# Row transposes two tiles ahead go first in each routed tile, and the split expert weights are stored by one transfer from ScalarE's queue

## The chip, the cores and the metric

The kernel runs on one core of one Trainium2 chip. The metric is device time in microseconds (us) of one execution; lower is better. The engines are TensorE (PE; its weight loads are listed as PEld), VectorE (DVE), ScalarE (ACT), GpSimd (POOL) and SyncE (SP), which only issues transfers. Names with a q (SPq, ACTq, PEldq) are instructions that the sequencer of an engine handles itself: DMA issues, register work, semaphore waits.

## The reference

A gated cross-attention block and then a mixture-of-experts block, on 16 batches of 256 tokens of width 512 (4096 tokens). Cut to what matters here, the second block on the normalised tokens `x`:

```python
logits = x @ gate_w.T                       # E = 8 experts
routing_weights, selected = jax.lax.top_k(jax.nn.softmax(logits), 2)     # normalised to sum 1
out = silu(x @ shared_gate.T) * (x @ shared_up.T) @ shared_down.T        # shared expert, width 704
g = einsum('nh,eih->nei', x, expert_gate)   # routed experts, width 352
u = einsum('nh,eih->nei', x, expert_up)
y = einsum('nei,ehi->neh', silu(g) * u, expert_down)
out = out + einsum('neh,ne->nh', y, combine)
return x1 + tanh(g_ffn) * out
```

The kernel computes only the two chosen experts of a token: the tokens are sorted by expert into tiles of 128 rows, gathered, computed and added to the output.

## The kernel before

Three stages follow one another on the core. `scores_stage` and `mix_stage` (0 to about 489 us of the profile) are the attention block and are not touched. `ffn_stage` is the rest. Every matmul operand of large size is kept as a high part (rounded to the fp32r format by ScalarE) and a low part (the remainder, by VectorE), and products are made with both parts.

`ffn_stage` has two parts.

**The shared part** (about 489 to 779 us) runs over `NS = 96` steps, `RS = 6` for each of the 16 batches. A step n does the up and gate products of one 128-wide slice of the shared expert (`up_shared`, line 1438), `silu_shared` and `high_shared` on ScalarE, `h_shared` and `low_shared` on VectorE, and two steps later `down_shared` (line 1450). In some of its steps it also prepares the weights of the routed experts, in 42 chunks (`NM`), one every second step. Chunk m is a piece of an expert's weight matrix: SyncE loads it (`load_raw`, step 2m+1), ScalarE makes its high part (`chunk_high_of`, line 1134, step 2m+5), VectorE its low part (`chunk_low_of`, line 1321, same step). The first 14 (`KEPT`) stay in `ring`, the SBUF buffer of weights. For the other 28 both parts go to two staging buffers in turn, `halves` and the space of `ht_split`, and from there to DRAM (`store_split`, line 1056, step 2m+6: two transfers, of up to 352 KB each). `chunk_high_of(m + 2)` takes the same staging buffer and so waits for the landing of the store of chunk m (`split_store`). SyncE's queue holds, in program order, also the activations of the next batch but one (`load_xt`, 2 x 512 KB, step r = 0), and at r = 4 the stores of the finished output (`store_acc`) and, after these have landed, the loads of the next (`load_acc`); it waits for each in turn.

**The routed part** (about 779 us to the end) runs over `NJ = 71` tiles. In iteration j of the loop TensorE does `up_routed(j + 1)` (16 matmuls), two register look-ups for tile j+2 (`look_up`: the buffer of its expert's weights, and how much of the weight loading it needs), `turn_h(j)` (3 transposes of the activations `h` into `h_ps`), `turn_x(j + 2)` (4 transposes of the gathered rows `xg` into `x_ps`) and `down_routed(j - 1)` (6 matmuls). ScalarE does `silu_routed(j + 1)`, `ht_high_of(j)`, `xe_high_of(j + 2)`, `y_of(j - 1)`; VectorE `h_routed(j + 1)`, `ht_low_of(j)`, `xe_low_of(j + 2)`. GpSimd alternates `fetch(i)` (indirect gather of the rows of tile i, line 1405) and `scatter(i - 4)` (indirect accumulate of a finished tile into the output, line 1415). A scatter waits until the one before it has landed, since two of them may add to the same row. SyncE meanwhile loads the weights of experts 2 to 7 into `ring`, in pieces of 640 KB, one at a time.

The waits that bind the two parts to each other and to their buffers, word for word:

```python
act.wait_ge(split_store[m % 2], 32 * ((m - KEPT) // 2))         # chunk_high_of
pe.wait_ge(xe_low, j + 1)                                       # up_routed
wait_alone(pe, ex_loaded, needed, passed)                       # up_routed
wait_alone(pool, scattered[1 - k], 16 * ((j + 1) // 2), passed) # scatter
```

Of the kernel before, what the change touches and what calls it, by code (L numbers as in the profile page):

```python
# [918 lines left out]
def ffn_stage(nc, io, keep):  # L919
    ctx = ExitStack()  # L920
    with ctx:
# [92 lines left out]
        def store_step(m):  # L1014
            return 2 * m + 6
# [16 lines left out]
        @block.sync  # L1032
        def _(sp):
            def load_xt(b):
                wait(sp, gu_made, RS * (b - 1))
                for q in range(2):
                    sp.dma_start(xt[:, b % 2, q, :, :].bitcast(F32), io["xt_row"](2 * b + q)).then_inc(xt_loaded[b % 2], 16)

            def load_acc(b, q):
                wait(sp, acc_store[q], 16 * b)  # L1040
                sp.dma_start(acc[:, q, :], io["x1_row"](2 * b + q)).then_inc(acc_loaded[q], 16)

            def store_acc(b, q):
                sp.wait_ge(acc_ready, 2 * b + q + 1)
                sp.dma_start(io["out_row"](2 * b + q), acc[:, q, :]).then_inc(acc_store[q], 16)

            def load_raw(m):
                raw, x, c, _, _ = chunk(m)
                wait(sp, chunk_low, m - 1)
                sp.dma_start(raw, chunk_in_dram(io, x, c)).then_inc(raw_loaded[m % 2], 16)  # L1050

            def store_split(m):
                _, x, c, *halves = chunk(m)
                sp.wait_ge(chunk_low, m + 1)
                for p, part in enumerate(halves):
                    sp.dma_start(io["expert_split"](p, x, c), part.bitcast(F32)).then_inc(split_store[m % 2], 16)

            for s in keep["x1_store"] + keep["xn_store"] + keep["xt_store"]:
                sp.wait_ge(s, 16 * B)
            sp.sem_inc(ex_loaded, 16)  # L1060
            load_xt(0)
            load_xt(1)
            for q in range(2):
                load_acc(0, q)
            for n in range(NS + RS):
                b, r, _ = of_step(n)
                if r == 0 and 1 <= b < B - 1:
                    load_xt(b + 1)
                for m in range(NM):
                    if load_step(m) == n:  # L1070
                        load_raw(m)
                    if store_step(m) == n and m >= KEPT:
                        store_split(m)
                if r == 4 and b >= 1:
                    for q in range(2):
                        store_acc(b - 1, q)
                    if b < B:
                        for q in range(2):
                            load_acc(b, q)

            for k in range(2):
                sp.wait_ge(split_store[k], 16 * (NM - KEPT))
            for x in range(2, E):
                if x < 4:
                    sp.wait_ge(down_made, NS)
                else:

                    last = sp.value_load(ends[0:1, x - 4:x - 3], min_val=NS, max_val=NS + NJ)
                    sp.wait_ge(down_made, last)
                at = buffer_start(x)  # L1090
                done = 16 + 16 * PIECES * (x - 2)
                width = (EXW - 2 * DIM) // (PIECES - 1)
                for i in range(PIECES - 1):
                    sp.dma_start(ring[:, at + i * width:at + (i + 1) * width].bitcast(F32),
                                 io["expert_piece"](x, i * width, width)).then_inc(ex_loaded, 16)
                    sp.wait_ge(ex_loaded, done + 16 * (i + 1))
                sp.dma_start(ring[0:TAIL, at + EXW - 2 * DIM:at + EXW].bitcast(F32),
                             io["expert_tail"](x)).then_inc(ex_loaded, 16)
                sp.wait_ge(ex_loaded, done + 16 * PIECES)

        @block.scalar
        def _(act):
# [26 lines left out]
            def chunk_high_of(m):  # L1129
                raw, _, _, high, _ = chunk(m)  # L1130
                act.wait_ge(raw_loaded[m % 2], 16 * (m // 2 + 1))
                if m >= KEPT + 2:
                    act.wait_ge(split_store[m % 2], 32 * ((m - KEPT) // 2))
                act.activation(high, raw, ACT.Copy, scale=ALPHA).then_inc(chunk_high, 1)

            for n in range(NS):
                silu_shared(n)
                high_shared(n)
                if n == 2:
                    exponentials()  # L1140
                for m in range(NM):
                    if chunk_step(m) == n:
                        chunk_high_of(m)
# [22 lines left out]
                               scale=slots[:, j, 1:2].bitcast(F32)).then_inc(y_ready, 1)  # L1166

            for k in range(2):
                act.wait_ge(split_store[k], 16 * (NM - KEPT))
            xe_high_of(0, 0)  # L1170
            xe_high_of(1, 1)
            silu_routed(0, 0)
            for j in range(NJ):
                k = j % 2
                if j + 1 < NJ:
                    silu_routed(j + 1, 1 - k)
                ht_high_of(j, k)
                if j + 2 < NJ:
                    xe_high_of(j + 2, k)
                if j >= 1:  # L1180
                    y_of(j - 1, 1 - k)
            y_of(NJ - 1, (NJ - 1) % 2)
# [2 lines left out]
        def _(dve):  # L1185
# [171 lines left out]
            for j in range(NJ):  # L1357
                k = j % 2
                if j + 1 < NJ:
                    h_routed(j + 1, 1 - k)  # L1360
                ht_low_of(j, k)
                if j + 2 < NJ:
                    xe_low_of(j + 2, k)

        @block.gpsimd
        def _(pool):
# [60 lines left out]
        def _(pe):  # L1427
# [61 lines left out]
            def buffer(j):  # L1489
                return pe.value_load(experts[0:1, 1, j:j + 1], min_val=0, max_val=3)  # L1490

            held = {}

            def look_up(j):
                held[j] = buffer(j), pe.value_load(experts[0:1, 2, j:j + 1], min_val=16, max_val=16 + 16 * PIECES * (E - 2))

            def up_routed(j, k):
                r, needed = held[j]
                pe.wait_ge(xe_low, j + 1)
                if j == 1:  # L1500
                    pe.wait_ge(acc_ready, 2 * (B - 1))
                else:
                    pe.wait_ge(h_ready, NS + j - 1 if j else NS)
                wait_alone(pe, ex_loaded, needed, passed)
                for c in range(KC):
                    for p in range(2):
                        for side in range(2):
                            at = part_start(p, c) + side * INT
                            mm = pe.matmul(gu_routed(k, side), xt[:, k, 0, p, c * P:(c + 1) * P],  # L1509
                                           ring[:, bass.ds(r * EXW + at, INT)], start=(c == 0 and p == 0),  # L1510
                                           stop=(c == KC - 1 and p == 1))
                mm.then_inc(gu_made, 1)

            def down_routed(j, k):
                r, _ = held.pop(j)
                pe.wait_ge(ht_low, j + 1)
                if j < 2:
                    pe.wait_ge(acc_ready, 2 * B)
                else:
                    pe.wait_ge(y_ready, j - 1)  # L1520
                for c in range(IC):
                    rows = chunk_shape(KC + c)[0]
                    for p in range(2):
                        mm = pe.matmul(y_routed(k), ht[0:rows, k, p, c * P:(c + 1) * P],  # L1524
                                       ring[0:rows, bass.ds(r * EXW + part_start(p, KC + c), DIM)],
                                       start=(c == 0 and p == 0), stop=(c == IC - 1 and p == 1))
                mm.then_inc(down_made, 1)

            pe.wait_ge(h_pad, 1)
            pe.wait_ge(chunk_low, NM)  # L1530
            look_up(0)
            look_up(1)
            up_routed(0, 0)
            for j in range(NJ):
                k = j % 2
                if j + 1 < NJ:
                    up_routed(j + 1, 1 - k)
                if j + 2 < NJ:
                    look_up(j + 2)
                turn_h(j, k)  # L1540
                if j + 2 < NJ:
                    turn_x(j + 2, k)
                if j >= 1:
                    down_routed(j - 1, 1 - k)
            down_routed(NJ - 1, (NJ - 1) % 2)
# [2 lines left out]
def build(nc, a, out):  # L1548
# [20 lines left out]
    def expert_split(p, x, c):  # L1569
# [2 lines left out]
        at = part_start(p, c)  # L1572
        return scratch["expert_s"][x, 0:rows, at:at + width]

    def shared_split(p, n):

        (rows, width), (first, at) = shared_shape(n), shared_part(p, n)
# [2 lines left out]
    def shared_chunk(n):  # L1580
# [22 lines left out]
        "out_row": lambda t: out_tiles[t], "out_pad": out_tiles[NT], "out_rows": out,  # L1603
        "xn_rows": scratch["xn_s"], "xn_pad": xn_tiles[NT],
        "table": scratch["table_s"].rearrange("(p j) o -> p j o", p=P), "table_cells": scratch["table_s"],
        "expert_split": expert_split, "shared_split": shared_split, "shared_chunk": shared_chunk,
        "shared_whole": scratch["shared_s"],
        "expert_piece": lambda x, at, n: scratch["expert_s"][x, :, at:at + n],
        "expert_tail": lambda x: scratch["expert_s"][x, 0:TAIL, EXW - 2 * DIM:EXW],
# [80 lines left out]
```

## Time and profile before

| | |
|---|---|
| three runs | 1235.0, 1238.09, 1242.79 us; median 1238.09 |
| profiled execution, its own time | 1241.13 us |
| its span, first to last instruction | 1239.2 us |
| mean granted TensorE clock | 0.942 of full |
| PE busy (share of the span) | 1081.4 us (87%) |
| DVE / ACT / POOL busy | 611.9 / 500.9 / 575.0 us |
| moved by DMA | 251.58 MB, mean 203 GB/s |

The span leaves out 1.9 us of the profiled execution's own time. PE is busy most of the time, but its busy share says little about one stage: the sections below look at stretches. A row of a timeline gives start, duration, engine, line, operation, destination and source, how many instructions it merges, and in brackets how long the engine had been idle before it and what ended that.

### The profile page before, as it was taken

What the parts mean: (1) busy time and instruction counts of PE and PEld (TensorE: products, weight loads), DVE (VectorE), ACT (ScalarE), POOL (GpSimd) and SP (SyncE); (2) the same over time, 40 slices, a digit from 0 to 9 for tenths busy, and PEclk for the clock granted to TensorE, in tenths of its full rate; (3) what the DMA queues carried; (4) which work ended last, traced back from release to release, by engine and by line L of the source; (5) the groups of instructions that cost most, each with busy time, mean ns of one, the idle gap of its engine ahead of it and who ended that gap; (6) DMA issues with size and microseconds to landing.
All of it is one profiled execution on the core that took longest, in us unless ns stands there. A gap on an engine that the chain in (4) does not pass through costs nothing.

```text
span 1239.2 us, 21252 instructions
## 1 busy us (share of the span) xinstructions
PE 1081.4 (87%) x6586; PEld 956.2 (77%) x6586; DVE 611.9 (49%) x1170; ACT 500.9 (40%) x953; POOL 575.0 (46%) x531
## 2 busy tenths in 40 slices
PE   6999996999999996999889898888888888888883
PEld 5999985898988885889878787766776776677772
DVE  7766655776777775665444444322222322233221
ACT  3444444555455553434334333233333333333331
POOL 7898844666566650077730000144444443444442
PEclk7999998888899878999999898999999999999997
DMA  9988848676566646366777777588776867454543
GB/s 363 328 300 300 307 150 314 236 267 221 199 210 218 220 170 224 132 185 206 233 255 250 267 234 246 161 204 201 186 174 141 197 144 191 88 90 85 97 86 43
DMA packets 102956, 251.58 MB, mean 203 GB/s; under 512 B 13632, under 2 KB 22336, under 8 KB 102112
## 3 DMA queue, kind: packets, MB, share of 16 engines
q1 hardware_dynamic: 73568, 178.24, 42.5%
q0 software_dynamic: 24704, 63.93, 23.0%
q10 hardware_dynamic: 4608, 8.39, 1.8%
q8 instruction: 49, 0.80, 0.3%
q14 instruction: 27, 0.22, 0.1%
HBM read 146.30 MB, written 104.21 MB: 202 GB/s over the span
## 4 chain that ended last, share of the span: by engine, by line
PE 43%; DMA 17%; DVE 10%; issue 8%; ACT 4%; SPq 2%; POOL 1%; DVEq 0%; ACTq 0%; POOLq 0%
PE mm_ps L1509 13%; PE mm_ps L1524 7%; PE mm_ps L1438 6%; PE y_ps L903 5%; DMA out_dram<-pair,slots 4%; DMA c_in<-ctx_dram 3%; DMA expert_s<-halves 3%; DMA expert_s<-ht_split 3%; PE mm_ps L1450 3%; PE h_ps L1486 2%; PE x_ps L1465 2%; DMA pair<-xn_s,slots 2%; DMA out_dram<-acc 2%; PE u_ps L861 2%; PE o_ps L876 2%
## 5 line engine op out<-in xcount | busy, mean ns | idle before, releaser
L1415 POOL DMA_INDIRECT out_dram<-pair,slots x71 | 113.0, 1592 | 236.6 <-ACT pair L1165 160.9
L1509 PEld LDWEIGHTS mm_ps<-ring,xt 128*128 128x128 f32 x1136 | 182.9, 189 | 51.1 <-issue 50.9
L1509 PE MATMUL mm_ps<-ring,xt 128*128 x1136 | 203.0, 331 | 21.1 <-DVE xt L1349 18.9
L1438 PEld LDWEIGHTS mm_ps<-xt,ring 128*128 128x128 f32 x1408 | 185.2, 197 | 44.7 <-issue 37.3
L1438 PE MATMUL mm_ps<-xt,ring 128*128 128x256 f32 x1408 | 188.7, 288 | 33.3 <-DVE h L1294 24.4
L1339 DVE SCALAR_TENSOR_TENSOR h<-silu,mm_ps 128x352 f32<-128x352 f32 x71 | 37.0, 521 | 259.8 <-ACT silu L1148 259.8
L1405 POOL DMA_INDIRECT pair<-xn_s,slots x71 | 70.6, 995 | 174.8 <-issue 148.5
L1524 PE MATMUL mm_ps<-ring,ht_split 128*128 (+1 forms) x426 | 116.3, 408 | 0.0
L1148 ACT ACTIVATE silu<-mm_ps 128x352 f32<-128x352 f32 x71 | 33.0, 464 | 176.1 <-PE mm_ps L1509 176.1
L1450 PE MATMUL mm_ps<-ring,a_split 128*128 128x512 f32 x352 | 100.8, 406 | 3.3 <-DVE a_split L1304 3.3
L903 PE MATMUL y_ps<-ring 128*128 128x512 f32 x384 | 95.9, 407 | 7.5 <-DVE ring L780 7.5
L451 PE MATMUL w_ps<-ring 128*128 128x512 f32 x384 | 97.3, 403 | 2.3 <-ACT w_out L260 2.1
L836 POOL TENSOR_TENSOR w_out<-w_out,affine 128x512 f32<-128x512 f32 x32 | 41.2, 1287 | 115.4 <-ACT w_out L669 115.4
L903 PEld LDWEIGHTS y_ps<-ring 128*128 128x128 f32 x384 | 73.8, 196 | 25.2 <-DVE ring L780 9.7
L1524 PEld LDWEIGHTS mm_ps<-ring,ht_split 128*128 128x128 f32 (+1 forms) x426 | 75.0, 189 | 12.8 <-issue 0.4
L451 PEld LDWEIGHTS w_ps<-ring 128*128 128x128 f32 x384 | 71.0, 192 | 17.3 <-ACT w_out L260 2.6
L1389 POOL DMA_INDIRECT table_s<-put_rec,put_at x64 | 66.1, 1033 | 27.4 <-issue 14.6
L1165 ACT ACTIVATE pair<-mm_ps,slots 128x512 f32<-128x512 f32 x71 | 48.9, 689 | 60.1 <-PE mm_ps L1524 55.7
L1486 PE MATMUL h_ps<-ident,h 128*128 128x128 f32 x213 | 36.8, 282 | 39.1 <-issue 39.1
L1450 PEld LDWEIGHTS mm_ps<-ring,a_split 128*128 128x128 f32 x352 | 61.9, 196 | 11.1 <-DVE a_split L1304 3.7
L1486 PEld LDWEIGHTS h_ps<-ident,h 128*128 128x128 f32 x213 | 22.2, 140 | 57.2 <-issue 57.1
L861 PE MATMUL u_ps<-ring 128*128 128x256 f32 x384 | 60.1, 323 | 4.1 <-issue 2.7
(178 smaller groups left out, 1891.8 us busy)
## 6 DMA issues: line engine op xcount, KB each, us to landing
ring<-expert_s SPq DMA_DIRECT2D x36, 640.0 KB, 5.4
x_in<-x_dram SPq DMA_DIRECT2D x32, 512.0 KB, 6.1
xt_s<-xt_split SPq DMA_DIRECT2D x32, 512.0 KB, 2.6
xt<-xt_s SPq DMA_DIRECT2D x32, 512.0 KB, 6.5
ring<-shared_s SPq DMA_DIRECT2D x4, 2112.0 KB, 9.9
pair<-gu_dram SPq DMA_DIRECT2D x24, 352.0 KB, 4.3
ct_in<-ctx_t_dram SPq DMA_DIRECT2D x16, 512.0 KB, 6.4
c_in<-ctx_dram SPq DMA_DIRECT2D x16, 512.0 KB, 6.7
```

The costliest lines, as they stand in the source:

```text
L451: mm = pe.matmul(w_ps[:, :], a[:, k, q, c, :], w[:, c, :], start=(c == 0 and n == 0), stop=(c == KC - 1 and n == 2))
L861: mm = pe.matmul(u_ps[:, i, (h % 2) * S:(h % 2 + 1) * S], c[:, k, kt, h * HD:(h + 1) * HD], a[:, h, kt, :], start=(n == 0), stop=(n == 5))
L903: mm = pe.matmul(y_ps[:, q, :], a[:, q, c, :], w[:, c, :], start=(c == 0 and n == 0), stop=(c == KC - 1 and n == 2))
L1165: act.activation(y_out[:, k, :], y_routed(k), ACT.Identity, scale=slots[:, j, 1:2].bitcast(F32)).then_inc(y_ready, 1)
L1389: pool.indirect_dma_start(io["table_cells"], bass.IndirectOffsetOnAxis(ap=put_at[:, k, r, q:q + 1], axis=0), put_rec[:, k, r, q, :], None) ...
L1405: pool.indirect_dma_start(xg[:, k, :], None, io["xn_rows"], bass.IndirectOffsetOnAxis(ap=slots[:, j, 0:1], axis=0)).then_inc(xg_loaded[k], 16)
L1415: pool.indirect_dma_start(io["out_rows"], bass.IndirectOffsetOnAxis(ap=slots[:, j, 0:1], axis=0), y_out[:, k, :], None, compute_op=ALU.add ...
L1438: mm = pe.matmul(gu_shared(k, side), ring[:, at:at + P], xt[:, b % 2, :, p, c * P:(c + 1) * P], start=(c == 0 and p == 0), stop=(c == KC - ...
L1450: mm = pe.matmul(y_shared(b, q), a_split[:, n % 4, p, q * P:(q + 1) * P], ring[:, at:at + DIM], start=(r == 0 and p == 0), stop=(r == SR))
L1486: mm = pe.transpose(h_ps[:, c * P:(c + 1) * P], h[:, k, c * P:(c + 1) * P], ident[:, :])
L1509: mm = pe.matmul(gu_routed(k, side), xt[:, k, 0, p, c * P:(c + 1) * P], ring[:, bass.ds(r * EXW + at, INT)], start=(c == 0 and p == 0), st ...
L1524: mm = pe.matmul(y_routed(k), ht[0:rows, k, p, c * P:(c + 1) * P], ring[0:rows, bass.ds(r * EXW + part_start(p, KC + c), DIM)], start=(c = ...
```

## The change

Two edits, in all engines that they touch.

**Order in the routed part.** TensorE transposes the rows of tile j+2 (`turn_x`) before the activations of tile j (`turn_h`). ScalarE and VectorE take their parts in the same order. The two look-ups are separated: the one of the buffer stays ahead of the transposes, the one of the needed count moves between the transposes and `down_routed`.

**Store of the split chunks.** ScalarE issues it in the step in which SyncE did (2m+6, after `high_shared`), as one transfer of both parts, where SyncE issued two. The bytes and the layout in DRAM stay the same; the waits on `split_store` are halved to match.

```diff
@@ SyncE
-            def store_split(m):
-                _, x, c, *halves = chunk(m)
-                sp.wait_ge(chunk_low, m + 1)
-                for p, part in enumerate(halves):
-                    sp.dma_start(io["expert_split"](p, x, c), part.bitcast(F32)).then_inc(split_store[m % 2], 16)
...
-                    if store_step(m) == n and m >= KEPT:
-                        store_split(m)
@@ ScalarE
-                    act.wait_ge(split_store[m % 2], 32 * ((m - KEPT) // 2))
+                    act.wait_ge(split_store[m % 2], 16 * ((m - KEPT) // 2))
                 act.activation(high, raw, ACT.Copy, scale=ALPHA).then_inc(chunk_high, 1)
+
+            def store_split(m):
+                _, x, c, _, _ = chunk(m)
+                rows, width = chunk_shape(c)
+                act.wait_ge(chunk_low, m + 1)
+                act.dma_start(io["expert_pair"](x, c), parts[m % 2][0:rows, :, 0:width].bitcast(F32)).then_inc(split_store[m % 2], 16)
 
             for n in range(NS):
                 silu_shared(n)
                 high_shared(n)
+                for m in range(KEPT, NM):
+                    if store_step(m) == n:
+                        store_split(m)
...
-                ht_high_of(j, k)
                 if j + 2 < NJ:
                     xe_high_of(j + 2, k)
+                ht_high_of(j, k)
@@ VectorE
-                ht_low_of(j, k)
                 if j + 2 < NJ:
                     xe_low_of(j + 2, k)
+                ht_low_of(j, k)
@@ TensorE
+            def look_up_buffer(j):
+                held[j] = buffer(j)
+
+            def look_up_needed(j):
+                needed[j] = pe.value_load(experts[0:1, 2, j:j + 1], min_val=16, max_val=16 + 16 * PIECES * (E - 2))
...
-                wait_alone(pe, ex_loaded, needed, passed)
+                wait_alone(pe, ex_loaded, needed.pop(j), passed)
...
                 if j + 2 < NJ:
-                    look_up(j + 2)
+                    look_up_buffer(j + 2)
+                    turn_x(j + 2, k)
                 turn_h(j, k)
                 if j + 2 < NJ:
-                    turn_x(j + 2, k)
+                    look_up_needed(j + 2)
                 if j >= 1:
                     down_routed(j - 1, 1 - k)
@@ DRAM views
+    def expert_pair(x, c):
+
+        rows, width = chunk_shape(c)
+        first = scratch["expert_s"][x, 0:rows, :]
+        if c < KC:
+            both = first[:, 0:2 * KC * width].rearrange("p (h c n) -> p h c n", h=2, c=KC)
+            return both[:, :, c, :]
...
```

TensorE, one iteration of the routed loop, from the end of `up_routed` to the start of `down_routed`. `experts` is the table that the look-ups read, `x_ps` takes the rows, `h_ps` the activations. Before:

```order
L1509 MATMUL mm_ps<-ring,xt 128x352
L1490 TENSOR_LOAD experts
L1490 ISA x2
L1495 TENSOR_LOAD experts
L1495 ISA x2
L1486 MATMUL h_ps<-ident,h 128x128 x3
L1465 MATMUL x_ps<-ident,pair 128x128 x4
L1524 ISA
L1524 MATMUL mm_ps<-ring,ht_split 128x512
```

The same place on TensorE in the changed kernel:

```order
L1513 MATMUL mm_ps<-ring,xt 128x352
L1491 TENSOR_LOAD experts
L1491 ISA x2
L1466 MATMUL x_ps<-ident,pair 128x128 x4
L1487 MATMUL h_ps<-ident,h 128x128 x3
L1499 TENSOR_LOAD experts
L1499 ISA x2
L1528 ISA
L1528 MATMUL mm_ps<-ring,ht_split 128x512
```

One of the two look-ups moved behind the seven transposes, and the two groups of transposes changed places.

ScalarE in the shared part, from the high part of the first chunk that is stored to that of the next. Before:

```order
L1134 ACTIVATE halves<-pair 128x704
L1114 ACTIVATE silu<-mm_ps 128x256
L1123 ACTIVATE a_split<-h 128x256
L1116 ACTIVATE silu<-mm_ps 64x256
L1125 ACTIVATE a_split<-h 64x256
L1126 ACTIVATE a_split<-h 64x256
L1134 ACTIVATE ht_split<-pair 128x704
```

The same place on ScalarE in the changed kernel:

```order
L1126 ACTIVATE halves<-pair 128x704
L1106 ACTIVATE silu<-mm_ps 128x256
L1115 ACTIVATE a_split<-h 128x256
L1132 DMA expert_s<-halves 128x2x704
L1108 ACTIVATE silu<-mm_ps 64x256
L1117 ACTIVATE a_split<-h 64x256
L1118 ACTIVATE a_split<-h 64x256
L1126 ACTIVATE ht_split<-pair 128x704
```

The store stands behind the `high_shared` of the next step, where SyncE's queue had it among its own transfers:

```order
L1041 DMA acc<-x_s 128x512 x2
L1050 DMA pair<-gu_dram 128x704
L1037 DMA xt<-xt_s 128x1024 x2
L1056 DMA expert_s<-halves 128x704 x2
```

This is SyncE before, around the start of a batch; the rows of line 1056 are gone from it in the changed kernel.

## Rows read from the trace of the kernel before

**Rows 1.** Busy time by stretches: two batches without stores, then the eight with them

```profile
core 0: us, PE busy (x) PEld busy (x) DVE busy (x) ACT busy (x) POOL busy (x), PEclk, DMA share, GB/s
563.41:594.00 30.59, 30.59 (x223) 28.75 (x222) 17.47 (x35) 14.17 (x32) 23.14 (x39) 1.00 0.63 196
594.00:749.00 155.00, 131.22 (x884) 120.73 (x884) 68.86 (x136) 56.08 (x128) 29.16 (x47) 0.95 0.78 255
```

**Rows 2.** The chain that ended last, at a stall of the shared part

```profile
638.56 9.38 DMA expert_s<-ht_split
```

**Rows 3.** Timeline of the same stretch, all engines

```profile
637.12 0.90 SPq L1037 DMA_DIRECT2D xt<-xt_s  x2
638.07 1.37 SPq L1056 DMA_DIRECT2D expert_s<-ht_split  x2
648.02 0.79 ACT L1134 ACTIVATE ht_split<-pair 128x704 fp32r<-128x704 f32 x1 [5.21 <-DMA expert_s<-ht_split]
650.75 0.42 ACT L1123 ACTIVATE a_split<-h 128x256 fp32r<-128x256 f32 x1 [1.67 <-DVE h L1294]
650.87 3.24 PE L1438 MATMUL mm_ps<-xt,ring 128*128 128x256 f32 x16 [3.83 <-DVE h L1294]
```

**Rows 4.** Timeline of one routed tile, PE, ACT, DVE and POOL

```profile
1104.24 2.83 PE L1509 MATMUL mm_ps<-ring,xt 128*128 x16 [0.26 <-DVE xt L1349]
1105.58 1.59 POOL L1415 DMA_INDIRECT out_dram<-pair,slots  x1 [3.06 <-ACT pair L1165]
1107.47 1.00 POOL L1405 DMA_INDIRECT pair<-xn_s,slots  x1 [0.30 <-issue]
1107.62 0.52 PE L1486 MATMUL h_ps<-ident,h 128*128 128x128 f32 x3 [0.54 <-issue]
1107.97 0.60 PE L1465 MATMUL x_ps<-ident,pair 128*128 128x128 f32 x4
1108.33 1.63 PE L1524 MATMUL mm_ps<-ring,ht_split 128*128 x6
1109.24 0.69 DVE L1349 SCALAR_TENSOR_TENSOR xt<-xt,x_ps 128x512 fp32r<-128x512 f32 x1
1109.99 0.69 ACT L1165 ACTIVATE pair<-mm_ps,slots 128x512 f32<-128x512 f32 x1 [0.78 <-PE mm_ps L1524]
1110.22 2.85 PE L1509 MATMUL mm_ps<-ring,xt 128*128 x16 [0.27 <-DVE xt L1349]
1111.55 1.59 POOL L1415 DMA_INDIRECT out_dram<-pair,slots  x1 [3.08 <-ACT pair L1165]
```

**Rows 5.** TensorE's sequencer in that tile: duration ns, then start

```profile
L1490 PEldq TENSOR_LOAD <-experts x1: 307/307/307, 1106.2 to 1106.2; - x1
L1495 PEldq SEQ_ASSERT  x1: 18/18/18, 1107.4 to 1107.4; - x1
L1524 PEldq FUSED_REGOPS  x6: 46/46/51, 1107.9 to 1108.5; - x6
```

**Rows 6.** The chain that ended last, the last scatters

```profile
1213.77 4.76 DMA out_dram<-pair,slots
...
1219.31 4.67 DMA out_dram<-pair,slots
```

**Rows 7.** Line 1056, the two transfers of the store issued at 650.1 us

```profile
DMA to landing us min/median/max: 3.2/3.4/3.6
```

**Rows 8.** Line 262, 256 KB stores that ScalarE issues in the first stage

```profile
L262 ACTq DMA_DIRECT2D gate_s<-w_out x32: 338/341/404, 28.6 to 191.7; - x32
DMA to landing us min/median/max: 2.0/4.6/8.0
```

**Rows 9.** Issue to landing, 787 to 1062 us: the gathers, then the scatters

```profile
DMA to landing us min/median/max: 3.7/5.6/7.2
...
DMA to landing us min/median/max: 4.6/4.9/8.0
```

**Rows 10.** Line 1415, all scatters: duration ns, then start of the first and last

```profile
L1415 POOL DMA_INDIRECT out_dram<-pair,slots x71: 1552/1593/1644, 804.3 to 1230.3; - x71
```

More of the change, by code:

```diff
@@ L1081, in _ @@
             for k in range(2):
-                sp.wait_ge(split_store[k], 16 * (NM - KEPT))
+                sp.wait_ge(split_store[k], 8 * (NM - KEPT))
             for x in range(2, E):
@@ L1168, in _ @@
             for k in range(2):
-                act.wait_ge(split_store[k], 16 * (NM - KEPT))
+                act.wait_ge(split_store[k], 8 * (NM - KEPT))
             xe_high_of(0, 0)
@@ L1490, in buffer @@
                 return pe.value_load(experts[0:1, 1, j:j + 1], min_val=0, max_val=3)
-            held = {}
-            def look_up(j):
-                held[j] = buffer(j), pe.value_load(experts[0:1, 2, j:j + 1], min_val=16, max_val=16 + 16 * PIECES * (E - 2))
+            held, needed = {}, {}
+            def look_up_buffer(j):
+                held[j] = buffer(j)
+            def look_up_needed(j):
+                needed[j] = pe.value_load(experts[0:1, 2, j:j + 1], min_val=16, max_val=16 + 16 * PIECES * (E - 2))
             def up_routed(j, k):
-                r, needed = held[j]
+                r = held[j]
                 pe.wait_ge(xe_low, j + 1)
@@ L1514, in down_routed @@
             def down_routed(j, k):
-                r, _ = held.pop(j)
+                r = held.pop(j)
                 pe.wait_ge(ht_low, j + 1)
@@ L1530, in _ @@
             pe.wait_ge(chunk_low, NM)
-            look_up(0)
-            look_up(1)
+            for j in range(2):
+                look_up_buffer(j)
+                look_up_needed(j)
             up_routed(0, 0)
@@ L1573, in expert_split @@
         return scratch["expert_s"][x, 0:rows, at:at + width]
+    def expert_pair(x, c):
[4 more added lines that the diff above has]
+            return both[:, :, c, :]
+        if c < NC - 1:
+            both = first[:, part_start(0, KC):EXW - 2 * DIM].rearrange("p (h c n) -> p h c n", h=2, c=IC - 1)
+            return both[:, :, c - KC, :]
+        return first[:, EXW - 2 * DIM:EXW].rearrange("p (h n) -> p h n", h=2)
     def shared_split(p, n):
@@ L1605, in build @@
         "table": scratch["table_s"].rearrange("(p j) o -> p j o", p=P), "table_cells": scratch["table_s"],
-        "expert_split": expert_split, "shared_split": shared_split, "shared_chunk": shared_chunk,
+        "expert_split": expert_split, "expert_pair": expert_pair, "shared_split": shared_split, "shared_chunk": shared_chunk,
         "shared_whole": scratch["shared_s"],
```

## The prediction

> **What bounds the kernel now.** I first compared stretches, because PE's 87% over the span hides where it idles. In the two batches of the shared part without stores PE is busy all of the time, 15.3 us a batch; in the eight batches with stores it is busy 131.2 of 155.0 us, 19.4 us a batch, at a granted clock of 0.95 [rows 1]. So 155.0 - 8 x 15.3 = 32.6 us are lost there: 23.8 as idle time, the rest as slower matmuls around the idle time. The chain of waits says on what: once a batch it runs through the landing of a store of split weights, 9.38 us in the batch shown [rows 2]. The timeline shows the loop: SyncE issues the store at 638.07, behind the 1 MB of `load_xt` at 637.12; ScalarE sits 5.21 us until it lands, since the next high part goes into the same staging buffer; `silu_shared` is queued behind that on ScalarE, and PE sits 3.83 us for `h` [rows 3].
>
> The routed part is a steady loop of 5.98 us a tile (1104.24 to 1110.22) [rows 4]. PE has two gaps in it: 0.54 us ahead of `turn_h`, "issue", and 0.27 us ahead of `up_routed`, for `xe_low`. The sequencer's rows explain the first: the look-ups begin at 1106.2 and end at 1107.4, and the transposes start after them [rows 5], while the last matmul of `up_routed` ended at 1107.07. The second is the chain `turn_x` to ScalarE to VectorE, whose last part ends at 1109.93, as late as `down_routed` (1109.96) [rows 4]. PE's own work is 5.98 - 0.81 = 5.17 us a tile. Next to it stands another loop, on GpSimd: each scatter waits for the landing of the one before. When nothing else delays them, they follow at 5.54 us (1213.77 to 1219.31), 4.76 of it the transfer [rows 6].
>
> **The store, what is removed.** SyncE loses 56 issues; that gives nothing by itself, since no engine waits for an issue in these rows, only for a landing. What counts is that the store no longer stands behind `load_xt` in one queue. How late may it land? After a landing ScalarE needs 651.17 - 647.94 = 3.2 us until it would issue the next store from that buffer (the landing is at 638.56 + 9.38, the end of `high_shared` at 650.75 + 0.42) [rows 2, 3]. Two chunks take a third of a batch, 2 x 5.1 = 10.2 us at PE's pace. So a store stalls the loop only if it takes over 10.2 - 3.2 = 7.0 us; one that always takes L costs 1.5 x (L + 3.2) us a batch.
>
> **What L will be.** No row has a 704 KB transfer from ScalarE's queue, so I bound it. Low end: the two transfers at 650.1 landed 3.6 us after their issue at most [rows 7], and the first issue takes some 0.45, so 4.05 us, about 2.0 of it fixed (a 256 KB store took 2.0 at the least [rows 8]) and 2.05 data. High end with the same traffic: the FIFO case, 9.4 [rows 2]. Between them: if two busy queues share the engines evenly, the data part doubles, L = 2.0 + 4.1 = 6.1 us. ScalarE's 256 KB stores beside heavy traffic took 4.6 in the median, and scaled by size that is 2.0 + 2.6 x 2.75 = 9.2 [rows 8]; but in that stage GpSimd's queue was busy too. I take the even share, as two busy queues are what there will be.
>
> The Trainium skill, "DMA: Bandwidth & Descriptors", section "Issuing engines are not separate DMA queues", says that transfers of ScalarE and SyncE run on the same 16 engines and interleave, and that issuing from both only saves issue time; its section "Queues, rings and completion order" says that each engine goes round-robin over the queues it has work for. The first rule alone would make L stay at 9.4, the second gives the even share.
>
> **What then is late next.** With L = 6.1 the store hides. The next limit is the DMA engines: their busy share of 0.78 over 155.0 us is 120.9 us, 15.1 a batch, against PE's 15.3 [rows 1]. Two resources each full at the same pace do not fit together without waits (loads of raw chunks behind `load_xt`, some stores over 7 us), so I add 0.9 us: 16.2 us a batch. Gain: 8 x (19.4 - 16.2) = 25.6, taken as **26 us**. Bounds: all 32.6, or little.
>
> **The store, what is added.** ScalarE issues 28 transfers. One of one part took it 0.34 us, 0.40 at the most [rows 8]; SyncE needed 1.37 for two [rows 3]; so 28 x 0.34 to 28 x 1.4 = 10 to 39 us of ScalarE's time. ScalarE is busy 56.1 of 155.0 us [rows 1]; 2 issues a 10.2 us interval fit into its idle time. I cost it at nothing. The added wait on `chunk_low` stands behind `high_shared`, whose `h` VectorE makes after that low part, so it is met when it is reached. What is queued behind it is `silu_shared` and, over it, PE.
>
> **The order in the routed part.** With one look-up ahead of the transposes, half of the 1.4 us of sequencer time (1106.2 to the transposes at 1107.62 [rows 4, 5]) goes: the sequencer is ready near 1106.9, before the matmuls end, and the gap of 0.54 is gone. The second look-up comes between transposes and `down_routed`. Today the sequencer reaches `down_routed` at 1107.9, its matmuls start at 1108.33 [rows 4, 5], a lead of about 0.4; the look-up costs 0.7; so 0.3 us of gap return (bounds 0 and 0.7). `turn_x` earlier by its place and by the look-up ends `xe_low` some 0.8 us sooner, before `down_routed` ends, so the 0.27 goes. PE's loop becomes 5.17 + 0.3 = 5.5 us (bounds 5.2 and 5.9).
>
> But the scatter loop does not shrink. A scatter takes 4.9 us in the median to land [rows 9], and 1219.31 - (1213.77 + 4.76) = 0.78 us pass until the next [rows 6]: 5.68 us a tile. So **the bound moves from PE to the scatters**. From the first of the 71 scatters, 804.3, to the last, 1230.3, are 70 intervals, 426 us [rows 10], 6.09 a tile. At 5.68 they are 398 us. To this I add 14 us: 7.7 for what 6.09 has over the steady 5.98 (scatters of up to 8.0 us to land [rows 9]) and 6 for the gathers, next (0.17 more in some 35 tiles). Gain: 426 - 412 = **14 us** (bounds 0 and 28).
>
> `turn_x` is moved past `turn_h` towards its gather. A gather is issued 1.89 us behind a scatter (1105.58, 1107.47) and took 5.6 us in the median while weights load, 7.2 at the most [rows 4, 9]; behind it come 2.64 us of PE (transposes and `down_routed`, 1107.62 to 1109.96, and the 0.3 of the look-up), 0.03 and 0.69 of `y_of`, and 0.87 to the second scatter after it (1110.68 to 1111.55) [rows 4]. Sum 11.7 us for two tiles, 5.85 each: just above the scatter loop.
>
> **Sum.** 1241.1 - 26 - 14 = 1201 for the profiled execution. It lies 3.0 us above the median of the runs shown, so **1198** against 1238.1.
>
> **Rivals.**
> - *The queue changes nothing* (the first rule above): the engines are full, the store lands after 9 us from any queue, and the shared part keeps at least three quarters of its stall. For it: busy share 0.78 in the mean even with the stalls. Against: the 1 MB ahead of the store leaves its way. Then 1198 + 20 = 1218. Chance 0.15.
> - *Nothing in the routed part*: gathers while weights load come 6.3 us after their issue, so that two tiles take 12.4, or the second look-up gives back the first. For it: landings of up to 7.2 [rows 9]. Against: the median of 5.6. 1198 + 14 = 1212. Chance 0.17.
> - *Slower*: ScalarE waits on its own store longer than today. If L in its queue is 13 us, a batch takes 1.5 x 16.2 = 24.3 us, 39 more in eight, less 14 from the routed part: 1263. It turns the sign from L = 10.9 on (21.15 us a batch). For it: a 256 KB store of that queue once took 8.0 us [rows 8]. Against: 9.4 with everything ahead in one queue. Chance 0.04.
> - *Both better*: L stays under 7 and the raw loads come in time, 15.3 us a batch, and routed tiles at 5.68 throughout: 1238 - 32 - 26 = 1180. Chance 0.08.
>
> **How the numbers follow.** The forecast, 1190 to 1209, has 0.56; the rivals 0.44. The range goes from the better case to a weaker form of both first rivals together: 1180 to 1223; it leaves out some 0.1 above and 0.05 below. A change within 1% (1226 to 1250) is about what measurement cannot tell from none; faster by more than that holds in the forecast, in most of the first two rivals and in the last: 0.91. Within: 0.06. Slower: 0.03.
>
> **What the changed profile would show.** Shared part: ScalarE's waits for `expert_s` under 10 us in sum over the 28 chunks, a store landing in 6 to 7 us, DMA share over 0.9, batches of 16 us. Routed part: no gap ahead of the row transposes, 0.3 us ahead of `down_routed`, scatters released by the scatter before and not by ScalarE, 5.7 to 5.8 us apart. I am wrong if stores take 9 us again, if raw loads become what ScalarE waits for, or if PE waits for gathers in most tiles.

## The result and the profile after

The changed kernel took 1217.8 us in the median of 5 runs (1212.82 to 1219.7), the kernel before 1238.09 (1233.71 to 1242.79): ratio 0.984, 95% interval 0.980 to 0.987. It is faster by 20 us, about half of the 40 that were forecast. The profiled execution took 1212.82 us, the fastest of the five, so its 28 us against the profiled one of before show more than the medians do.

What each edit did can be read apart at the first scatter, which is taken here as the end of the shared part. This is the row of all scatters (duration in ns, then the start of the first and of the last), and under it the time from issue to landing:

```profile
L1416 POOL DMA_INDIRECT out_dram<-pair,slots x71: 1552/1592/1644, 768.6 to 1201.9; - x71
...
DMA to landing us min/median/max: 4.4/4.8/6.6
```

The first scatter comes at 768.6, not 804.3: **35.7 us gained** before it. The last comes 433.3 us later, where it came 426.0 later [rows 10]: **7.3 us lost**. 35.7 - 7.3 = 28.4 is the difference of the spans, 1239.2 - 1210.9 = 28.3.

**Shared part.** Busy time by stretches, the eight batches with stores:

```profile
core 0: us, PE busy (x) PEld busy (x) DVE busy (x) ACT busy (x) POOL busy (x), PEclk, DMA share, GB/s
594.00:716.30 122.30, 121.47 (x871) 113.31 (x869) 69.41 (x136) 55.57 (x126) 29.04 (x45) 1.00 0.94 317
```

The same eight batches took 155.0 us [rows 1], so 32.7 of the 35.7 us come from them and 3 from what follows up to the first scatter. PE is busy in 121.47 of 122.30 us, its clock is full, and the DMA engines' share rose from 0.78 to 0.94. The store of line 1132 and ScalarE's waits for it:

```profile
L1132 ACTq DMA_DIRECT2D expert_s<-halves x14: 329/366/399, 590.8 to 724.0; - x14
L1132 ACTq DMA_DIRECT2D expert_s<-ht_split x14: 329/366/415, 595.9 to 729.5; - x14
...
  ACT ht_split L1126: 3.9, 2
  ACT halves L1126: 1.4, 1
...
DMA to landing us min/median/max: 3.2/5.5/11.4
```

ScalarE waits 5.3 us in sum over the 28 chunks, and an issue costs it 0.37 us. The same view of the kernel before, for its line 1056, has 37.6 us of waits:

```profile
  ACT ht_split L1134: 20.0, 5
  ACT halves L1134: 17.6, 4
...
DMA to landing us min/median/max: 2.1/7.0/9.8
```

**Routed part.** Who waited for whom, longest first (total us, times, longest):

```profile
POOL out_dram L1416 <- DMA out_dram<-pair,slots: 151.8, 51, 5.2
...
POOL out_dram L1416 <- ACT pair L1166: 79.8, 17, 7.6
...
PEld x_ps L1466 <- DMA pair<-xn_s,slots: 65.7, 50, 3.4
...
PE x_ps L1466 <- DMA pair<-xn_s,slots: 51.4, 42, 3.1
```

As forecast, most scatters are now released by the scatter before them. The last row is what the prediction had named as a sign that it is wrong: PE waits for gathered rows in 42 of the 71 tiles, 51.4 us in sum. Before it waited in five:

```profile
PE x_ps L1465 <- DMA pair<-xn_s,slots: 4.2, 5, 1.2
```

The timeline of one such place in the changed kernel, PE, ACT and POOL, can be set beside [rows 4]:

```profile
958.93 1.59 POOL L1416 DMA_INDIRECT out_dram<-pair,slots  x1 [4.47 <-DMA out_dram<-pair,slots]
...
960.82 1.00 POOL L1406 DMA_INDIRECT pair<-xn_s,slots  x1 [0.30 <-issue]
...
964.69 1.59 POOL L1416 DMA_INDIRECT out_dram<-pair,slots  x1 [2.87 <-DMA out_dram<-pair,slots]
...
967.06 0.88 PE L1466 MATMUL x_ps<-ident,pair 128*128 128x128 f32 x4 [3.12 <-DMA pair<-xn_s,slots]
967.74 0.85 PE L1487 MATMUL h_ps<-ident,h 128*128 128x128 f32 x3
...
968.55 2.67 PE L1528 MATMUL mm_ps<-ring,ht_split 128*128 x6
...
971.05 2.72 PE L1513 MATMUL mm_ps<-ring,xt 128*128 x16
971.25 0.69 ACT L1166 ACTIVATE pair<-mm_ps,slots 128x512 f32<-128x512 f32 x1 [2.14 <-PE mm_ps L1528]
972.81 1.59 POOL L1416 DMA_INDIRECT out_dram<-pair,slots  x1 [5.22 <-ACT pair L1166]
...
975.86 2.82 PE L1513 MATMUL mm_ps<-ring,xt 128*128 x16
```

Two things stand in it. First the loop: the scatter at 958.93, the gather behind it on the same engine, its landing, the transposes, the down products, `y_of`, and the scatter after next at 972.81. That is 13.88 us for two tiles. Second, the down products take 2.67 us here, where they took 1.63 [rows 4]. The granted clock, the column behind the busy times, goes with it:

```profile
961.20:964.00 2.80, 2.75 (x17) 2.45 (x16) 0.02 (x1) 0.71 (x2) 0.62 (x1) 1.00 0.88 157
966.90:968.60 1.70, 1.54 (x8) 1.18 (x8) 0.00 (x0) 0.60 (x1) 0.68 (x1) 0.63 1.00 152
968.60:971.20 2.60, 2.60 (x7) 2.09 (x8) 1.15 (x2) 0.49 (x1) 0.00 (x0) 0.58 0.87 234
971.20:973.90 2.70, 2.70 (x20) 2.69 (x19) 0.00 (x0) 0.78 (x2) 1.09 (x1) 1.00 0.09 23
```

Behind the idle 3.12 us TensorE ran at 0.63 and 0.58 of full speed, near its lower level (1.2 of 2.4 GHz), and then at the upper one again. Of the 13 waits for a gather over 1.5 us, ten were followed by down products of 2.25 to 2.92 us; the ten came after waits of 1.61 to 3.12 us. After waits under 1.5 us they took at most 1.72. So a long wait for a gather is mostly paid again in slow products, and those stand in the same loop.

The 70 intervals between the 71 scatters sum it up. Before, 65 lay under 7 us, 5.97 in the mean, and 5 over it, 7.6 in the mean. After, 56 lie under 7 us, 5.78 in the mean, and 14 over it, 7.84 in the mean. The ordinary interval got shorter by 0.19 us, 56 x 0.19 = 11 us; the long ones became 9 more, each some 1.9 us over an ordinary one of before, 17 us. (The five that were long before grew by 0.24 each, 1 us more.)

### The profile page after: what moved, and what is told of

Same layout as the page of the kernel before. It is cut to its first block, busy times and chain, and to the rows that moved or that the text cites. A ratio compares the mean times of both kernels' runs of the same rounds, so it can differ in the third digit from the quotient of the medians.

```text
span 1210.9 us, 21224 instructions
## 1 busy us (share of the span) xinstructions
PE 1071.7 (89%) x6586; PEld 959.3 (79%) x6586; DVE 601.5 (50%) x1170; ACT 496.6 (41%) x953; POOL 577.0 (48%) x531
## 4 chain that ended last, share of the span: by engine, by line
PE 32%; DMA 26%; DVE 10%; issue 8%; ACT 4%; POOL 2%; SPq 0%; DVEq 0%; POOLq 0%; ACTq 0%
DMA out_dram<-pair,slots 15%; PE mm_ps L1439 11%; DMA pair<-xn_s,slots 8%; PE mm_ps L1451 5%; PE y_ps L903 5%; PE mm_ps L1528 3%; POOL out_dram L1416 2%; PE u_ps L861 2%; DVE xt_split L787 2%; PE o_ps L876 1%; PE x_ps L1466 1%; PE mm_ps L1513 1%; DVE x_xn L745 1%; DMA c_in<-ctx_dram 1%; DVE o_stats L727 1%
## 5 line engine op out<-in xcount | busy, mean ns | idle before, releaser
L1513 PEld LDWEIGHTS mm_ps<-ring,xt 128*128 128x128 f32 x1136 | 190.9, 193 | 13.8 <-issue 7.9
L1439 PEld LDWEIGHTS mm_ps<-xt,ring 128*128 128x128 f32 x1408 | 179.7, 191 | 18.5 <-issue 9.1
L1439 PE MATMUL mm_ps<-xt,ring 128*128 128x256 f32 x1408 | 182.3, 282 | 9.4 <-DMA xt<-xt_s 8.0
L1528 PE MATMUL mm_ps<-ring,ht_split 128*128 (+1 forms) x426 | 127.4, 438 | 3.9 <-issue 3.2
L1528 PEld LDWEIGHTS mm_ps<-ring,ht_split 128*128 128x128 f32 (+1 forms) x426 | 82.7, 204 | 30.2 <-issue 16.9
L1451 PE MATMUL mm_ps<-ring,a_split 128*128 128x512 f32 x352 | 97.7, 396 | 3.2 <-DVE a_split L1305 3.2
L1466 PE MATMUL x_ps<-ident,pair 128*128 128x128 f32 x284 | 47.4, 291 | 52.7 <-DMA pair<-xn_s,slots 51.4
L1466 PEld LDWEIGHTS x_ps<-ident,pair 128*128 128x128 f32 x284 | 31.9, 144 | 68.5 <-DMA pair<-xn_s,slots 65.7
L1350 DVE SCALAR_TENSOR_TENSOR xt<-xt,x_ps 128x512 fp32r<-128x512 f32 x71 | 48.8, 687 | 69.6 <-ACT xt L1159 68.6
L1159 ACT ACTIVATE xt<-x_ps 128x512 fp32r<-128x512 f32 x71 | 42.4, 598 | 64.7 <-PE x_ps L1466 64.2
```

The lines of the kernel that those rows point to most:

```text
L1350: dve.scalar_tensor_tensor(out=xt[:, k, 0, 1, :], in0=xt[:, k, 0, 0, :].bitcast(F32), scalar=1.0 - SPLIT, in1=x_ps[:, :], op0=ALU.mult, op ...
L1439: mm = pe.matmul(gu_shared(k, side), ring[:, at:at + P], xt[:, b % 2, :, p, c * P:(c + 1) * P], start=(c == 0 and p == 0), stop=(c == KC - ...
L1451: mm = pe.matmul(y_shared(b, q), a_split[:, n % 4, p, q * P:(q + 1) * P], ring[:, at:at + DIM], start=(r == 0 and p == 0), stop=(r == SR))
L1466: mm = pe.transpose(x_ps[:, c * P:(c + 1) * P], xg[:, k, c * P:(c + 1) * P], ident[:, :])
```

## The experiments

Each ratio is against the kernel before in the same session: its median was 1239.3 us for e1 to e4, 1236.7 for e5 to e8 and 1235.5 for e9 and e10. "Routed part" is the time from the first scatter to the last in the profile, which shows one execution: that of the changed kernel took 5.0 us less than its median, that of e9 4.6 less, that of e10 7.1 more.

| kernel | median us | ratio, 95% interval | first scatter | routed part | PE waits for rows |
|---|---|---|---|---|---|
| before | 1238.1 | | 804.3 | 426.0 | 4.2 |
| changed | 1217.8 | 0.984, 0.980 to 0.987 | 768.6 | 433.3 | 51.4 |
| e1, store alone | 1208.3 | 0.975, 0.971 to 0.980 | 770.0 | 425.7 | 5.8 |
| e2, order alone | 1253.3 | 1.011, 1.008 to 1.015 | 798.3 | 439.7 | 56.3 |
| e3, changed, early gather | 1188.2 | 0.960, 0.954 to 0.965 | 768.3 | 408.4 | 23.8 |
| e4, SyncE, one transfer | 1240.0 | 0.999, 0.996 to 1.003 | 805.0 | 427.3 | 6.1 |
| e5, changed, both look-ups first | 1208.2 | 0.979, 0.975 to 0.984 | 767.9 | 429.4 | 44.5 |
| e6, store, look-up moved | 1213.6 | 0.982, 0.978 to 0.985 | 767.2 | 437.6 | 38.8 |
| e7, store, early gather | 1200.2 | 0.971, 0.967 to 0.976 | 770.9 | 419.8 | 0 |
| e8, e3 with plain scatters | 1128.7 | 0.913, 0.909 to 0.917 | 770.7 | 350.7 | 0 |
| e9, e3, both look-ups first | 1189.7 | 0.964, 0.961 to 0.967 | 769.4 | 404.6 | 8.1 |
| e10, gather one place earlier yet | 1189.6 | 0.963, 0.961 to 0.965 | 773.7 | 412.0 | 0 |

**e1 and e2: each half alone.** e1 is the change without its edits to the routed part, e2 the change without its store. In all cuts of code below, "..." marks what is left out.

```diff
 e1, TensorE (ScalarE and VectorE likewise)
-                    turn_x(j + 2, k)
+                    look_up_needed(j + 2)
                 turn_h(j, k)
                 if j + 2 < NJ:
-                    look_up_needed(j + 2)
+                    turn_x(j + 2, k)
```

Expected of e1:

> The store moved to ScalarE's queue as one transfer, the routed part in the order of before. Theory A (the two edits are independent; the store gave all of the gain and the order took some back): batches with stores at 15.3 to 15.8 us, first scatter near 769 us, the routed part (first to last scatter) 424 to 428 us as before, so 1241 - 35 = 1204 to 1210, faster than the changed kernel by 5 to 10 us. Rival B (an earlier start of the routed part is what slows it, and the order is innocent): routed part 432 us or more here too, total near the changed kernel's 1213 to 1218.

Expected of e2:

> The order of rows and activations and the separated look-ups alone, the store as before on SyncE. Theory A: shared part as before (first scatter near 804 us), routed part 431 to 435 us with PE waiting some 50 us in sum for gathered rows, total 1243 to 1250, slower than before by 0.3 to 0.8%. Rival B (the order is innocent): routed part 410 to 426 us, total 1224 to 1241.

Both came out on the side of theory A. With the store alone the routed part is what it was, 425.7 us, although it starts 34 us earlier; so the earlier start harms nothing, and the store alone is the better kernel. With the order alone the kernel is slower than before by 1.1%, the routed part 439.7 us, more than the 431 to 435 expected. The table of waits of e2 (total us, times, longest) shows the one for gathers again:

```profile
PEld x_ps L1465 <- DMA pair<-xn_s,slots: 70.5, 48, 4.4
...
PE x_ps L1465 <- DMA pair<-xn_s,slots: 56.3, 43, 4.1
```

By ratios the order costs 1.1% alone and 0.984 - 0.975 = 0.9% beside the store, 11 to 14 us; the profiles show 8 (433.3 - 425.7) and 14 (439.7 - 426.0). (The first scatter of the three kernels with the old store lies at 798.3, 804.3 and 805.0 us, which tells how far one profile can be trusted.)

**e4: the queue or the merging.** The kernel before, with its two transfers made one, still from SyncE.

```diff
-                for p, part in enumerate(halves):
-                    sp.dma_start(io["expert_split"](p, x, c), part.bitcast(F32)).then_inc(split_store[m % 2], 16)
+                sp.dma_start(io["expert_pair"](x, c), parts[m % 2][0:rows, :, 0:width].bitcast(F32)).then_inc(split_store[m % 2], 16)
...
```

> The kernel before with the store as one transfer, still issued by SyncE. Theory A (the queue is what matters: the store lands late because it stands behind the activations and the other transfers of SyncE): landings stay near 9 us, batches with stores at 18.5 to 19.4 us, total 1232 to 1241. Rival D (merging the two transfers is what sped up the store): batches under 17 us, total under 1222.

Ratio 0.999. Landings and ScalarE's waits:

```profile
  ACT halves L1134: 22.6, 4
  ACT ht_split L1134: 13.6, 5
...
DMA to landing us min/median/max: 3.4/8.1/10.8
```

One transfer in SyncE's queue takes 8.1 us in the median; the same transfer in ScalarE's took 5.5 and, in e1, 5.9. Merging alone gave nothing, so it is the queue that the store is issued from. The Trainium skill, "DMA: Bandwidth & Descriptors", section "Issuing engines are not separate DMA queues", says that transfers issued from several engines share the same 16 DMA engines and that spreading them only saves the time of issuing. Here the measurement differs on the second point: the landings became shorter too, 5.5 and 5.9 us in place of 8.1. The section "Queues, rings and completion order" of the same page says that a DMA engine takes the queues that have work for it in turn; the shorter landings agree with it.

The queue does two things, and the forecast looked at one. SyncE carries out its issues in program order, so a store can also be issued late. In e4, nine of the 28 stores were issued 2.2 to 3.9 us after VectorE had finished the low part, as here, behind the loads of `acc`, of a raw chunk and of `xt`:

```profile
634.94 0.89 DVE L1321 TENSOR_TENSOR ht_split<-pair,ht_split 128x704 fp32r<-128x704 f32 x1 [0.39 <-ACT ht_split L1134]
...
637.06 0.91 SPq L1037 DMA_DIRECT2D xt<-xt_s  x2
...
638.01 0.50 SPq L1056 DMA_DIRECT2D expert_s<-ht_split  x1
```

ScalarE issued all of its stores within 1.1 us of the low part. What the earlier issue and the shorter landing are worth, each by itself, no run separates.

**e3 and e10: the gather earlier.** GpSimd issued the gather of tile i behind the scatter of tile i-5. Three changed lines put it ahead of that scatter (e3, shown), or ahead of the one of tile i-6 (e10); nothing else of the changed kernel is touched.

```diff
-            for i in range(NJ + 4):
+            for i in range(NJ + 5):
                 if i < NJ:
                     fetch(i, i % 2)
-                if i >= 4:
-                    scatter(i - 4, i % 2)
+                if i >= 5:
+                    scatter(i - 5, (i - 5) % 2)
```

> The changed kernel with one edit on GpSimd: the gather of tile i is issued ahead of the scatter of tile i-5, not behind it, so that it starts about 4 us earlier. Theory A (the routed part is held by a loop over scatter, gather behind it, row transposes, down products and the next scatter but one): PE's waits for gathered rows fall from 50 us to under 5, the clock stays at full, scatters follow at 5.5 to 5.7 us throughout, the routed part takes 395 to 402 us, total 1180 to 1190. Rival C (the scatters themselves are late because of weight loading): routed part stays over 420 us, total over 1205.

> The early-gather kernel with the gather of tile i ahead of the scatter of tile i-6, one place further. If gathers issued behind a late scatter are what is left over the chain of scatters, PE's waits for gathered rows go to zero and tiles follow at the chain's 5.65 us: routed part 395 to 402 us, total 1174 to 1182. If the gather now holds up the scatter behind it (it waits for the row transposes of tile i-2), scatters start later and PE's results wait for their buffers: routed part 408 to 425 us, total 1187 to 1204.

e3 takes 1188.2 us, 4% under the kernel before; e9 and e10 equal it within their intervals, and no kernel with the whole output is faster. Its routed part is 408.4 us: 25 less than in the changed kernel, though not the 395 to 402 expected. The intervals between scatters: 68 under 7 us, 5.78 in the mean, and 2 over it. So the long intervals were the gather's; the ordinary one did not move. PE's waits fell to 23.8 us only, not under 5; a gather still stands behind the scatter of tile i-6, which may itself be late. In e10 they are gone, and ScalarE waits instead:

```profile
ACT pair L1166 <- DMA out_dram<-pair,slots: 273.1, 69, 6.0
```

`y_of` waits for its buffer, freed by the scatter two tiles back, on 69 of 71 tiles, and the routed part is 412.0 us: the second branch of what was expected of it, though in a profile slower than the median. By the medians e10 is neither better nor worse than e3.

**e7: is the order worth anything once gathers are early?** e3's edit on top of e1.

> Store on ScalarE, the order and look-ups of the kernel before, the gather ahead of the scatter of tile i-5. If PE's own loop of 5.98 us bounds that order, the early gather gives only the late gathers back: routed part 419 to 425 us, total 1199 to 1206, and the new order is worth 10 to 15 us once gathers are early (against 408 us of the early-gather kernel with the new order). If the early gather alone is what gave the gain and the order is worthless, routed part 405 to 412 us, total 1184 to 1192.

419.8 us, 6.00 a tile, as expected: PE's old loop of 5.98 [rows 4] is the bound. PE waits for no gather, and its idle time is that of its own loop, 39.1 us before `turn_h` and 16.8 before `up_routed`. Against e3 the order is worth 11 us there. The same order costs 8 to 14 us without the early gather.

**e8: what bounds e3.** Its scatter writes the rows and does not add them, so its output lacks the sums.

```diff
-                                            y_out[:, k, :], None, compute_op=ALU.add).then_inc(scattered[k], 16)
+                                            y_out[:, k, :], None).then_inc(scattered[k], 16)
```

> The changed kernel with the early gather, and with scatters that write their rows where the others add them to what is there; the adding is left out of the output. If the chain of scatters, each waiting for the landing of the one before, now sets the pace (5.7 us a tile), the period falls with the landing time: with landings of 3 to 4.5 us the tiles follow at 5.4 to 5.6 us, PE's own loop, routed part 385 to 398 us, total 1165 to 1178. If PE or the gathers set it, routed part stays at 403 to 410 us.

The routed part falls to 350.7 us, further than the 385 to 398 expected. The row of the scatters:

```profile
L1416 POOL DMA_INDIRECT out_dram<-pair,slots x71: 967/984/993, 770.7 to 1121.4; - x71
...
DMA to landing us min/median/max: 2.7/2.7/5.7
```

A plain scatter of the same rows lands in 2.7 us, the accumulating one in 4.9, so the chain needs 2.7 + 0.8 = 3.5 us a tile and is no bound. What is left is PE: 350.7 / 70 = 5.01 us a tile, busy in 341.73 of 350.70 us (its instruction on GpSimd is shorter too, 0.98 against 1.59 us). The difference to e3, 408.4 - 350.7 = 58 us, is what the accumulating scatters cost in all. It is not the chain alone: the gathers landed faster too, in 3.4 us in the median against 4.8 in e3, and PE's 23.8 us of waits for them are gone.

**e5, e6 and e9: the look-up.** e5 is the changed kernel with both look-ups ahead of the transposes; e6 has the old order of transposes, the second look-up behind them; e9 is e3 with both look-ups first.

```diff
 e5 and e9
                     look_up_buffer(j + 2)
+                    look_up_needed(j + 2)
                     turn_x(j + 2, k)
                 turn_h(j, k)
-                if j + 2 < NJ:
-                    look_up_needed(j + 2)
```

> The changed kernel with both look-ups ahead of the transposes again; rows still go before activations, store on ScalarE. Theory A1 (the loop through the gather is lengthened by everything between the row transposes and the end of the down products, the second look-up among it, so taking it out of there relieves the loop): routed part 426 to 431 us, against 433 of the changed kernel, total 1204 to 1212. Theory A2 (the early place of the row transposes alone costs it, the look-up is innocent): routed part 432 to 436, total 1212 to 1218.

> Store on ScalarE, activations before rows as in the kernel before, but the second look-up between the transposes and the down products. Theory A1: PE has less time in its loop ahead of the transposes and 0.3 to 0.7 us more behind them, so the gathers come late as well: PE waits for gathered rows 15 to 45 us (14 in all before), routed part 426 to 434 us, total 1206 to 1216. Theory A2 (only the place of the row transposes matters): routed part 410 to 424 us, total 1190 to 1204.

> The early-gather kernel (order of the change, store on ScalarE, gather ahead of the scatter of tile i-5), with both look-ups ahead of the transposes. If the chain of scatters at 5.7 us a tile is the bound, the place of a look-up cannot matter: routed part 404 to 410 us, total 1183 to 1190. If PE's waits for gathered rows (24 us in that kernel) cost it on top of the chain, taking the look-up out of the loop behind the gather gives some back: 398 to 403 us, total 1177 to 1183.

e6 is the telling one: the row transposes stay behind those of the activations, and still the routed part is 437.6 us, where e1 has 425.7, with PE waiting 38.8 us for gathers against 5.8. (The medians differ less: the ratios are 0.982 and 0.975, and their intervals overlap a little.) (The range of theory A1 ended at 434; its direction held, and A2, at most 424, falls.) So the early place of the row transposes is not needed for the loss; moving one look-up behind them is enough to bring it. e5's 429.4 us lies within theory A1's range, but its ratio overlaps that of the changed kernel; the late look-up's own share is not settled. With the gathers early it is nothing that the runs can tell: e9's ratio of 0.964 lies within the interval of e3, and its routed part of 404.6 us within the 404 to 410 expected if the chain of scatters is the bound. PE's waits for gathers fell there from 23.8 to 8.1 us and the time stayed, which speaks for that bound in e3.

## Why the prediction was wrong

**What bounds the kernel, and the store.** The stall and its loop were read rightly, and the stall went with the store. (Two slips of the text: two chunks take two thirds of a batch, not "a third", though the 10.2 us and the factor 1.5 are right; and in the rival "both better" routed tiles at 5.68 throughout would give 28 us, not 26.) The store was forecast to land in 6.1 us and landed in 5.5 in the median; it stalls a loop over 7.0 us only, and ScalarE's waits are 5.3 us in sum (under 10 forecast). The 0.9 us a batch that was added for two full resources did not come: 15.3 us a batch, not 16.2, with DMA at 0.94. The gain was 32.7 us in the eight batches, and 35.7 up to the first scatter, where 26 were forecast. The issues cost ScalarE 0.37 us each and PE nothing.

**PE's loop in the routed part.** Forecast 5.5 us a tile, 0.3 of it for the look-up between transposes and down products. The timeline above has a tile of 4.81 us (971.05 to 975.86), and e8 5.01 in the mean: the look-up is hidden at both places in an ordinary tile (behind a late gather it still left PE idle ahead of the down products, 3.2 us in six tiles), and the up products take 2.72 to 2.82 us, against 2.83 to 2.85 before. The bound did move to the scatters.

**The step that failed** is the sum of the loop through the gather, "11.7 us for two tiles, 5.85 each: just above the scatter loop", and with it the price of 6 us for all late gathers and the gain of 14 us. The routed part was forecast at 412 us and took 433.3. The loop is there, in the places named, but it is 13.88 us long at 958.93 to 972.81 (and 13.66 at the next such place, 978.31 to 991.97). Term by term: gather issued after 1.89 (same); landed after 6.20 (5.6 taken); transposes, look-up and down products to the end 4.17, 967.06 to 971.23 (2.64 taken); `y_of` and the wait of GpSimd 1.58 (1.59 taken). The largest error, 1.5 us, is in the third term: the transposes and products ran at the lower clock behind PE's wait, which the sum did not have. The landing added 0.6; its median was taken rightly (5.4 us while weights load), but the loop is set by the late ones, of up to 7.3. In a loop that makes PE wait for 2 or 3 us, its products may have to be priced at the lower level. The chain of scatters and the gather's loop then alternate, as in the three intervals from 972.81 to 991.97: 5.5, 5.5 and 8.2, 6.4 a tile.

The second fault was in the balance. In the old order the row transposes stand last, so only 1.99 us of PE follow the gather (1107.97 to 1109.96 [rows 4]) and its loop needs 1.89 + 5.6 + 1.99 + 0.03 + 0.69 + 0.87 = 11.1 us for two tiles, where PE's takes 11.96. The prediction did not work out this sum for the old order. The 0.9 us were the slack that kept the gathers ahead; the changed order both shortens PE's loop and lengthens the gather's, and has none left. The rival "nothing in the routed part", with 0.17, named this mechanism with the right place; even it took 12.4 us for two tiles and ended at no gain, not at a loss.

**Sum.** Two terms were mis-sized in opposite directions: the store by +10 us, the order by -21 in the profile (14 forecast, -7 measured). They partly cancelled. With the error of the order alone, 21 us by the profile and up to 28 by the ratios, the time would have been 1219 to 1226, at the edge of the range of 1180 to 1223 or past it, so that 1217.8 lies inside is in part luck. The gain, 1.6%, is just under half of the 3.2% forecast.

**What stays open.** How much of the order's loss is clock and how much is the gather's lateness was read from rows, not separated by a run. Both are of a size to matter. These are the routed parts of the changed kernel and of e1, in the columns of [rows 1]:

```profile
768.60:1201.90 433.30, 366.37 (x1973) 315.01 (x1971) 113.63 (x204) 146.25 (x274) 177.17 (x136) 0.95 0.61 137
770.00:1195.70 425.70, 357.61 (x1977) 295.68 (x1975) 119.06 (x204) 150.45 (x274) 177.23 (x136) 0.99 0.64 140
```

PE was busy 9 us longer at the lower mean clock, and waited 46 us more for gathers while its other idle time shrank. The ratios put the loss at 11 to 14 us, the profiles at 8 and 14. In e3 the ordinary interval is 5.78 us where the chain alone asks for 4.9 + 0.78 = 5.68.

## What to carry to other kernels

Before an engine's loop is made shorter, sum every other loop that shares a queue with it, with the prices that hold once that engine has to wait. The slack of the slow loop may be what hides a transfer. Free the transfer first (here three lines on GpSimd), and the shorter loop pays: the same order that cost 8 to 14 us gave 11 with the gather early. And a store that something waits for is better off in another queue than bulk loads that nobody waits for yet, even when both use the same DMA engines: here it was worth 31 us (e1).

## What the runs showed of the hardware

- An accumulating indirect scatter of a 128 x 512 fp32 tile landed in 4.9 us in the median (e3), a plain one of the same rows in 2.7 (e8), and the instruction on GpSimd took 1.59 and 0.98 us.
- After PE had been idle for 3.12 us, its granted clock was 0.63 and 0.58 in the next two stretches of 1.7 and 2.6 us, in the middle of a stage in which it is otherwise mostly full. At another place (985.9 to 990.4) an idle of 1.88 us, transposes at full clock and an idle of 0.64 us came first, and then down products at 0.54. The idle of 0.54 us of [rows 4] left it full. The Trainium skill, "TensorE: Matmul & The Clock Gate", Part 1, names the two levels; the trace agrees, with down products of 2.67 us at 0.58 against 1.65 at 1.00.
- With the stores in ScalarE's queue and the loads in SyncE's, the DMA engines were busy to 0.94 and moved 317 GB/s over 122 us while PE waited for almost nothing; with both in SyncE's queue the same work ran at 0.78 and 255 GB/s [rows 1].
